# The second layer's weight prepared in the second pass and turned by transposing DMAs

## Chip, cores and metric

The kernel runs on one core of a Trainium2 chip. The metric is the device time of one execution in microseconds; several runs are given with their median. A profiled execution has its own time, and its span runs from its first to its last instruction.

## What is computed

A spiking multilayer perceptron over T = 4 time steps, B = 32 images, C = 384 channels, H = 1536 hidden channels and N = 196 positions, all float32:

```python
x = x + conv(groupnorm(x))            # conv is what stands below
h = batchnorm(x, fc2_gamma, fc2_beta) # statistics over T, B, N
h = lif(h)                            # spikes 0 or 1, over the 4 steps
h = einsum('tbcn,hc->tbhn', h, fc1_w) + fc1_b
h = batchnorm(h, fc1_gamma, fc1_beta)
h = lif(h)
out = einsum('tbhn,ch->tbcn', h, fc2_w) + fc2_b
```

The group norm runs over two neighbouring images of one time step, with all their channels and positions. `lif` keeps a state v, adds (x - v)/1.5, fires where v reaches 1 and sets v to 0 there.

## The kernel before

The images are taken in pairs, so there are G = 16 tiles of x. Each has 4 pieces (one per time step) of 128 partitions x 2 images x 3 channel groups x 196 positions, 588 KB each. There are three passes.

**First pass** (statistics of x). SP loads all 64 pieces into `x_ring`, a ring of 4 tiles, in a loop over g and t; a tile is loaded when VectorE is done with the tile four before (`x_free`). VectorE takes three `bn_stats` per piece (line 478). Between the pieces SP also loads the weights (`W_PARTS`): the first layer's in four parts behind the pieces of tile 2, the second layer's in three parts, one per group k of output channels, behind pieces (5,0), (5,1), (5,2). Each weight is scaled by a power of two per row and split into two float16 numbers, high and low, since the spikes are exact in 8 bits: ScalarE sums magnitudes (`sum_magnitudes`, line 319), VectorE makes the scales (`weight_scales`, lines 465 to 469, after tile 4 for the first weight and after tile 7 for the second), ScalarE scales (lines 326 and 332), TensorE turns 128 x 128 blocks through PSUM (lines 811 and 817), ScalarE copies each turned block out twice, once in float32 and once rounded to float16 (lines 343 and 344), and GpSimd takes their difference as the low part (line 794). The results are `w1_hi`, `w1_lo`, `w2_hi` and `w2_lo`. Nine rounds turn the first weight and twelve the second.

After the last piece a chain over VectorE, TensorE and ScalarE (lines 513 to 559) makes the factors `affine1`. TensorE starts on the first tile's spikes at line 852.

**Second pass** (first layer). A job (s, m) is one tile s and one of 12 groups m of hidden channels: TensorE does 24 matmuls (line 869) into one half of PSUM, of two. ScalarE copies that half to one of 4 slots of `stage` (`keep_hidden`, line 371) and then normalises one of the 12 parts of tile s + 2 (`normalise`, line 362). VectorE counts statistics of the slot (line 605), and does a twelfth of the next tile's LIF steps (lines 582, 586, 594). SP stores the slot to DRAM (`store_hidden`, line 234), and after m = 8 loads tile s + 5 (`reload`). `keep_hidden(j)` waits for the matmuls of job j, for the count of job j - 4 and for the store of job j - 4. TensorE may start job j + 2 when `keep_hidden(j)` is done. Lines 371 and 362 stand in one queue, ScalarE's.

**Third pass** (second layer). Hidden channels come back from DRAM, are normalised and fired, and TensorE multiplies with `w2_hi` and `w2_lo` (line 886).

Of the kernel before, what the change touches and what calls it, by code (L numbers as in the profile page):

```python
# [14 lines left out]
P = 128  # L15
# [15 lines left out]

W_PARTS = {(2, t): (0, t) for t in range(4)}
W_PARTS.update({(5, t): (1, t) for t in range(KC)})
W1_PART = HC // 4
W_SCALED = (4, 7)
RESIDS = 3
# [28 lines left out]
def spiking_mlp(nc, x, fc1_w, fc1_b, fc1_gamma, fc1_beta, fc2_w, fc2_b, fc2_gamma, fc2_beta, out):  # L65
    with ExitStack() as ctx:
# [58 lines left out]
        o += HC * C  # L125
        w2_nat = mem[:, o:o + KC * H].rearrange("p (k h) -> p k h", k=KC)
        o += KC * H
        w_turned = mem[:, o:o + 4 * 512].rearrange("p (r n) -> p r n", r=4)
# [14 lines left out]

        w_loaded = [[sem(f"w1_loaded{i}") for i in range(4)], [sem(f"w2_loaded{i}") for i in range(KC)]]
        w_summed = sem("w_summed")
        par1_loaded = sem("par1_loaded")
# [42 lines left out]

        magnitudes = spikes2_mem[:, 11 * NS:11 * NS + H]  # L190

# [12 lines left out]
        def _(sp):  # L204
            def load_piece(g, r, t):
                sp.dma_start(x_ring[:, r, t, :, :, :].rearrange("p b k n -> p b (k n)"), dram(x, t, g)  # L206
                             ).then_inc(x_loaded[r][t], 16)

            def load_tile(g, r):
                for t in range(T):  # L210
                    load_piece(g, r, t)

            for g in range(G):
                if g >= XRING:
                    sp.wait_ge(x_free, g - XRING + 1)
                for t in range(T):
                    load_piece(g, g % XRING, t)
                    if (g, t) in W_PARTS:
                        n, i = W_PARTS[g, t]
                        here, there, rows = w_part(n, i)  # L220
                        sp.dma_start(here, there).then_inc(w_loaded[n][i], 16)  # L221

# [85 lines left out]
        def _(act):  # L308
# [3 lines left out]
            def sum_magnitudes(n, i):  # L312

                here, _, rows = w_part(n, i)
                act.wait_ge(w_loaded[n][i], 16)
                for j, row in enumerate(range(rows.start, rows.stop)):
                    if n or row:
                        act.wait_ge(w_summed, n * HC + row)
                    act.activation(magnitudes[:, 0:here.shape[2]], here[:, j, :], ACT.Abs,
                                   accum_out=tiny[:, n, row:row + 1]).then_inc(w_summed, 1)  # L320
# [4 lines left out]
            for m in range(HC):  # L325
                act.activation(w1_nat[:, m, :], w1_nat[:, m, :], ACT.Copy, scale=scale1[:, 0, m:m + 1]  # L326
                               ).then_inc(w_scaled, 1)
            for i in range(KC):
                sum_magnitudes(1, i)
            act.wait_ge(w_scales, 2)  # L330
            for k in range(KC):
                act.activation(w2_nat[:, k, :], w2_nat[:, k, :], ACT.Copy, scale=scale2[:, 0, k:k + 1]
                               ).then_inc(w_scaled, 1)

            for q in range(9 + HC):
                act.wait_ge(w_transposed, q + 1)
                if q >= 4:
                    act.wait_ge(w_lo_set, q - 3)
                if q < 9:
                    cols, high = 512, w1_hi[:, q // 3, (q % 3) * 512:(q % 3 + 1) * 512]  # L340
                else:
                    cols, high = C, w2_hi[:, q - 9, :]
                act.activation(w_turned[:, q % 4, 0:cols], psum[:, q % 4, 0:cols], ACT.Copy).then_inc(w_hi_set, 1)
                act.activation(high, psum[:, q % 4, 0:cols], ACT.Copy).then_inc(w_hi_set, 1)

# [28 lines left out]
            def scale_hidden(u, i):  # L374
# [79 lines left out]
        def _(dve):  # L454
# [17 lines left out]
            for g in range(G):  # L472
                r = g % XRING
                for t in range(T):
# [6 lines left out]
                    if t == T - 1:  # L481
                        if g == W_SCALED[0]:
# [124 lines left out]

            dve.wait_ge(w_lo_set, 9 + HC)
            g, r = pair_of(0), 0
# [31 lines left out]
            for s in range(LAST - 1):  # L641
# [17 lines left out]
            for m in range(HC):  # L659
# [9 lines left out]
                elif m == 9:  # L669
                    fire1(LAST + 1)  # L670

            chain_ops = [0, 0]

# [105 lines left out]
        def _(pool):  # L779
# [6 lines left out]

            for q in range(9 + HC):
                pool.wait_ge(w_hi_set, 2 * (q + 1))
                if q < 9:
                    cols, at_w = 512, (slice(None), q // 3, slice((q % 3) * 512, (q % 3 + 1) * 512))  # L790
                    high, low = w1_hi[at_w], w1_lo[at_w]
                else:
                    cols, high, low = C, w2_hi[:, q - 9, :], w2_lo[:, q - 9, :]
                pool.tensor_tensor(low, w_turned[:, q % 4, 0:cols], high, ALU.subtract).then_inc(w_lo_set, 1)

# [7 lines left out]
        def _(pe):  # L803
            pe.wait_ge(consts_set, 3)
            for q in range(9 + HC):
                if q >= 4:
                    pe.wait_ge(w_hi_set, 2 * (q - 3))
                if q < 9:
                    pe.wait_ge(w_scaled, 4 * (q % 3 + 1))
                    for i in range(4):  # L810
                        ins = pe.transpose(psum[:, q % 4, i * P:(i + 1) * P],  # L811
                                           w1_nat[:, 4 * (q % 3) + i, q // 3:C:KC], ident[:, :])
                else:
                    pe.wait_ge(w_scaled, HC + KC)
                    m = q - 9
                    for k in range(KC):
                        ins = pe.transpose(psum[:, q % 4, k * P:(k + 1) * P], w2_nat[:, k, m * P:(m + 1) * P],
                                           ident[:, :])
                ins.then_inc(w_transposed, 1)

            pe.wait_ge(w_hi_set, 2 * (9 + HC))
            pe.wait_ge(w_lo_set, 9 + HC)

# [32 lines left out]
            for j, (s, m) in enumerate(JOBS):  # L856
# [67 lines left out]
```

## Time and profile before

| | us |
|---|---|
| median of 3 runs | 1677.85 (1677.54 to 1677.99) |
| the profiled execution | 1677.9 |
| its span | 1676.0 |
| first pass, to the end of the last `bn_stats` | 117.2 |
| start of TensorE's first product (line 852) | 131.8 |
| second pass, line 869 | busy 752.9 |
| third pass, line 886, its four groups of 1152 matmuls | busy 965.6 |

Between 131.8 us and the end TensorE is at work nearly without a gap. The span is 1.9 us below the profiled execution's own time; that difference lies around the span.

### The profile page before, as it was taken

How to read it: one execution, taken by the hardware profiler on the slowest of the kernel's cores; microseconds unless marked ns; L12 is line 12 of the kernel's file. 1: busy time of each engine (PE TensorE's matmuls, PEld its weight loads, DVE VectorE, ACT ScalarE, POOL GpSimd, SP SyncE). 2: the span in 40 equal slices, each digit the busy share in tenths (PEclk: the TensorE clock that was granted, in tenths of full speed). 3: DMA queues.
4: the chain of work that ended last, by engine and by line, in shares of the span. 5: the costliest groups of instructions: out<-in, count | busy, mean ns of one | idle time of the engine just before them, and what ended most of it. 6: DMA issues, size and time to landing. Idle time of an engine off the chain costs nothing.

```text
span 1676.0 us, 23136 instructions
## 1 busy us (share of the span) xinstructions
PE 1568.5 (94%) x9334; PEld 908.4 (54%) x9334; DVE 1376.0 (82%) x2041; ACT 829.1 (49%) x733; POOL 103.8 (6%) x89
## 2 busy tenths in 40 slices
PE   0339999999999999999999999999999999999999
PEld 0215555555555555555555555555555555555555
DVE  6898866677777778897898999998888998888881
ACT  2627555555555555464553744544554445445530
POOL 0220000000000000000000100111111001111110
PEclk9969999999999999999999999999999999999999
DMA  9975766665566666545897599999998999999965
GB/s 362 397 274 204 258 259 260 257 260 226 236 254 267 250 269 250 210 195 220 314 323 270 192 340 328 306 296 295 302 300 309 319 342 282 281 281 304 298 215 150
DMA packets 127355, 459.04 MB, mean 274 GB/s; under 512 B 13712, under 2 KB 17296, under 8 KB 127248
## 3 DMA queue, kind: packets, MB, share of 16 engines
q1 hardware_dynamic: 110496, 421.43, 65.4%
q0 software_dynamic: 16320, 36.13, 12.0%
q8 instruction: 73, 1.20, 0.3%
q14 instruction: 34, 0.28, 0.0%
q10 hardware_dynamic: 432, 0.00, 0.0%
HBM read 264.85 MB, written 192.68 MB: 273 GB/s over the span
## 4 chain that ended last, share of the span: by engine, by line
PE 83%; DVE 8%; SPq 3%; DMA 3%; ACT 2%; issue 1%; ACTq 0%; DVEq 0%
PE psum L886 44%; PE psum L869 39%; DVE mem L605 3%; DMA x_mem<-in_x 2%; SPq L206 2%; DVE spikes_mem L478 2%; ACT x_mem L378 1%; DVE lif_state L685 1%; SPq L221 1%; DVE x_mem L688 1%; DVE spikes_mem L700 1%; PE psum L852 0%; DVE h_moments L708 0%; ACT x_mem L362 0%; DMA h_spill<-mem 0%
## 5 line engine op out<-in xcount | busy, mean ns | idle before, releaser
L869 PE MATMUL psum<-mem 128*128 128x392 fp8e4 x4512 | 752.9, 328 | 2.8 <-DVE mem L594 2.1
L869 PEld LDWEIGHTS psum<-mem 128*128 128x128 f16 x4512 | 436.2, 97 | 319.3 <-DVE mem L594 2.5
L605 DVE BATCH_NORM_STATS2 mem<-mem 128x6 f32<-128x392 f32 x768 | 377.6, 555 | 159.2 <-ACT mem L371 154.2
L371 ACT ACTIVATE mem<-psum 128x1568 f32<-128x1568 f32 x188 | 277.6, 1477 | 348.1 <-PE psum L869 346.9
L378 ACT ACTIVATE x_mem<-x_mem,affine 128x1568 f32<-128x1568 f32 x192 | 310.3, 1684 | 63.2 <-DMA x_mem<-h_spill 48.5
L685 DVE SCALAR_TENSOR_TENSOR lif_state<-x_mem 128x784 f32<-128x784 f32 x288 | 269.0, 966 | 66.0 <-ACT x_mem L378 65.7
L688 DVE SCALAR_TENSOR_TENSOR x_mem<-lif_state,x_mem 128x784 f32<-128x784 f32 x288 | 267.4, 966 | 0.6
L886 PE MATMUL psum<-mem,w_hi 128*128 128x392 fp8e4 x1152 | 244.3, 328 | 0.0
L886 PE MATMUL psum<-mem,w_lo 128*128 128x392 fp8e4 x1152 | 244.2, 328 | 0.0
L886 PE MATMUL psum<-spikes_mem,w_hi 128*128 128x392 fp8e4 x1152 | 238.5, 328 | 0.9 <-ACT mem L434 0.8
L886 PE MATMUL psum<-spikes_mem,w_lo 128*128 128x392 fp8e4 x1152 | 238.4, 328 | 0.0
L434 ACT ACTIVATE mem<-psum,par,scale 128x1568 f32<-128x1568 f32 x45 | 74.3, 1652 | 294.4 <-PE psum L886 294.4
L799 POOL DMA_DIRECT2D mem<-in_x x60 | 82.4, 2150 | 1454.9 <-ACT mem L434 1454.9
L886 PEld LDWEIGHTS psum<-spikes_mem,w_hi 128*128 128x128 f16 x1152 | 111.4, 97 | 81.9 <-ACT mem L434 1.2
L886 PEld LDWEIGHTS psum<-mem,w_hi 128*128 128x128 f16 x1152 | 111.6, 97 | 80.4
L886 PEld LDWEIGHTS psum<-mem,w_lo 128*128 128x128 f16 x1152 | 111.6, 97 | 80.4
L886 PEld LDWEIGHTS psum<-spikes_mem,w_lo 128*128 128x128 f16 x1152 | 111.5, 97 | 80.6
L362 ACT ACTIVATE x_mem<-x_mem,affine 128x392 f32<-128x392 f32 x190 | 130.4, 704 | 2.1 <-DVE affine L559 2.1
L478 DVE BATCH_NORM_STATS2 spikes_mem<-x_mem 128x6 f32<-128x392 f32 x192 | 95.3, 557 | 20.2 <-DMA x_mem<-in_x 19.2
L700 DVE TENSOR_SCALAR spikes_mem<-x_mem 128x3136 fp8e4<-128x3136 f32 x48 | 83.9, 1783 | 0.4
L700 DVE TENSOR_SCALAR mem<-x_mem 128x3136 fp8e4<-128x3136 f32 x48 | 83.6, 1782 | 0.0
L811 PE MATMUL psum<-ident,mem 128*128 128x128 f32 x36 | 9.2, 433 | 69.7 <-ACT mem L326 48.4
(98 smaller groups left out, 392.8 us busy)
## 6 DMA issues: line engine op xcount, KB each, us to landing
h_spill<-mem SPq DMA_DIRECT2D x192, 784.0 KB, 3.7
x_mem<-h_spill SPq DMA_DIRECT2D x96, 1568.0 KB, 11.9
x_mem<-in_x SPq DMA_DIRECT2D x112, 588.0 KB, 11.6
mem<-in_x POOLq DMA_DIRECT2D x60, 588.0 KB, 11.5
out<-mem SPq DMA_DIRECT2D x60, 588.0 KB, 8.3
mem<-in_x SPq DMA_DIRECT2D x4, 588.0 KB, 13.2
mem<-in_L_conv_fc_w SPq DMA_DIRECT2D x4, 576.0 KB, 11.5
mem<-in_L_conv_fc_w SPq DMA_DIRECT2D x3, 768.0 KB, 15.1
```

The lines of the kernel that those rows point to most:

```text
L362: act.activation(x_ring[:, r, t, :, k, :], x_ring[:, r, t, :, k, :], ACT.Identity, scale=affine1[:, g, e:e + 1], bias=affine1[:, g, T * KC ...
L371: act.activation(stage[:, j % STAGES, :].rearrange("p (t n) -> p t n", t=T), halves[:, j % 2, :, :], ACT.Copy).then_inc(g1_read, 1)
L378: act.activation(hid[:, u % UNITS, i, :], hid[:, u % UNITS, i, :], ACT.Identity, scale=affine2[:, 0, m:m + 1], bias=affine2[:, 1, m:m + 1] ...
L434: act.activation(resid[:, n % RESIDS, :, k, :], by_sample[:, e % 2, :, :], ACT.Identity, scale=scale2[:, 1, k:k + 1], bias=par2[:, 0, k:k ...
L478: ins = dve.bn_stats(stats[:, 6 * e:6 * e + 6], x_ring[:, r, t, :, k, :])
L605: ins = dve.bn_stats(h_stats[:, m, s * T + t, :], stage[:, j % STAGES, t * PN:(t + 1) * PN])
L685: ins = dve.scalar_tensor_tensor(out=state, in0=here, scalar=1.0, in1=here, op0=ALU.is_lt, op1=ALU.mult)
L688: ins = dve.scalar_tensor_tensor(out=after, in0=state, scalar=KEEP, in1=after, op0=ALU.mult, op1=ALU.add)
L700: dve.tensor_scalar(spikes2[n % 2][:, 2 * q:2 * q + 2, :], hid[:, u % UNITS, :, :], 1.0, None, ALU.is_ge, saturate=False).then_inc(spikes2 ...
L799: pool.dma_start(resid[:, n % RESIDS, t * PAIR:(t + 1) * PAIR, :, :].rearrange("p b k n -> p b (k n)"), dram(x, t, pair_of(n)), accum_op=A ...
L869: ins = pe.matmul(halves[:, j % 2, t, :], w[:, k, m * P:(m + 1) * P], spikes1[:, s % SPIKE_RING, k, t * PN:(t + 1) * PN], start=(n == 0), ...
L886: ins = pe.matmul(by_sample[:, e % 2, t * PAIR:(t + 1) * PAIR, :], w[:, m, k * P:(k + 1) * P], spikes2[n % 2][:, m, t * PN:(t + 1) * PN], ...
```

## The change

The second layer's weight is loaded, scaled and rounded in the second pass. SP issues its three loads behind the stores m = 2, 5 and 7 of tile s = 1; the three parts lie in `spikes2_mem`, which holds the statistics of x until `affine1` is complete, and which the third pass writes next. ScalarE sums magnitudes at s = 2, m = 0, 1, 2; VectorE makes the scales at s = 2, m = 5. For each k = 0, 1, 2 there are three steps of ScalarE, four jobs apart, from (2, 8) to (5, 4): scale the part in place, round it to float16 (`w2_high`), and issue two transposing DMAs from ScalarE's own queue, which write `w2_hi` and `w2_lo` of that k in their turned place. GpSimd takes the low part before it is turned, at 1536 columns in one instruction, between the second and the third step. TensorE, the copies out of PSUM and the twelve rounds for this weight are gone. `w2_high` and `w2_low` lie in `lif2_state`; for k > 0 rounding waits for the transposing DMAs of k - 1 (`w2_turned`).

```diff
-W_PARTS.update({(5, t): (1, t) for t in range(KC)})
+W2_TILE = 1
+W2_STEPS = {(2 + (8 + 4 * i) // HC, (8 + 4 * i) % HC): i for i in range(3 * KC)}
...
                 for m in range(HC):
                     store_hidden(JOB[s, m])
+                    if s == W2_TILE and m in (2, 5, 7):
+                        sp.wait_ge(affine1_ready, 3)
+                        load_weight(1, (2, 5, 7).index(m))
                     if m == 8:
                         reload(s + 1 + XRING)
...
-            for i in range(KC):
-                sum_magnitudes(1, i)
-            act.wait_ge(w_scales, 2)
-            for k in range(KC):
-                act.activation(w2_nat[:, k, :], w2_nat[:, k, :], ACT.Copy, scale=scale2[:, 0, k:k + 1]
-                               ).then_inc(w_scaled, 1)
-
-            for q in range(9 + HC):
+
+            for q in range(9):
...
+            def split_weight2(i):
+
+                k = i // 3
+                if i % 3 == 0:
+                    act.wait_ge(w_scales, 2)
+                    act.activation(w2_nat[:, k, :], w2_nat[:, k, :], ACT.Copy, scale=scale2[:, 0, k:k + 1]
+                                   ).then_inc(w2_scaled, 1)
+                elif i % 3 == 1:
+                    act.wait_ge(w2_scaled, k + 1)
+                    if k > 0:
+                        act.wait_ge(w2_turned, 32 * k)
+                    act.activation(w2_high, w2_nat[:, k, :], ACT.Copy).then_inc(w2_high_set, 1)
+                else:
+                    act.wait_ge(w2_high_set, k + 1)
+                    act.dma_start_transpose(w2_hi[:, :, k * P:(k + 1) * P], w2_high).then_inc(w2_turned, 16)
+                    act.wait_ge(w2_low_set, k + 1)
+                    act.dma_start_transpose(w2_lo[:, :, k * P:(k + 1) * P], w2_low).then_inc(w2_turned, 16)
...
                     if JOB[s, m] >= FIRST:
                         keep_hidden(JOB[s, m])
+                    if s == W2_TILE + 1 and m < KC:
+                        sum_magnitudes(1, m)
+                    if (s, m) in W2_STEPS:
+                        split_weight2(W2_STEPS[s, m])
...
-                        if g == W_SCALED[1]:
-                            weight_scales(1, scale2, KC)
                             dve.wait_ge(par2_loaded, 48)
...
+                    if s == W2_TILE + 1 and m == 5:
+                        weight_scales(1, scale2, KC)
...
+            for k in range(KC):
+                pool.wait_ge(w2_high_set, k + 1)
+                pool.tensor_tensor(w2_low, w2_nat[:, k, :], w2_high, ALU.subtract).then_inc(w2_low_set, 1)
...
+            pe.wait_ge(w2_turned, 32 * KC)
```

The wait at the diff's end stands ahead of TensorE's third pass; VectorE has the same ahead of its LIF steps of the second layer.

SP's queue around tile 5 of the first pass, before the change (`x_mem` is the ring of x, `mem` holds the weights):

```order
L206 DMA x_mem<-in_x 128x2x588 [waits x_free]
L221 DMA mem<-in_L_conv_fc_w 128x1536
L206 DMA x_mem<-in_x 128x2x588
L221 DMA mem<-in_L_conv_fc_w 128x1536
L206 DMA x_mem<-in_x 128x2x588
L221 DMA mem<-in_L_conv_fc_w 128x1536
L206 DMA x_mem<-in_x 128x2x588
```

and SP's queue in the second pass after the change, from the end of tile 0 to the reload of tile 1 (`h_spill` is the hidden layer in DRAM, `spikes_mem` the weight's new place):

```order
L243 DMA h_spill<-mem 128x1568 [waits g1_read] x3
L274 DMA par<-in_L_conv_fc_b 128x12x1
L274 DMA par<-in_L_conv_fc_gamma 128x12x1
L274 DMA par<-in_L_conv_fc_beta 128x12x1
L243 DMA h_spill<-mem 128x1568 [waits g1_read] x3
L218 DMA spikes_mem<-in_L_conv_fc_w 128x1536 [waits affine1_ready]
L243 DMA h_spill<-mem 128x1568 [waits g1_read] x3
L218 DMA spikes_mem<-in_L_conv_fc_w 128x1536 [waits affine1_ready]
L243 DMA h_spill<-mem 128x1568 [waits g1_read] x2
L218 DMA spikes_mem<-in_L_conv_fc_w 128x1536 [waits affine1_ready]
L243 DMA h_spill<-mem 128x1568 [waits g1_read]
L213 DMA x_mem<-in_x 128x2x588 [waits spikes1_ready]
```

The three loads have left the stream of x and stand between stores.

ScalarE's queue at the jobs (3, 3) to (3, 5) of the second pass, before the change, and then at (3, 4) and (3, 5) after it (`mem<-psum` is `keep_hidden`, `x_mem<-x_mem` is `normalise`, `lif_state` holds the split weight):

```order
L371 ACTIVATE mem<-psum 128x1568 [waits h_stored3,h_counted,g1_done]
L362 ACTIVATE x_mem<-x_mem,affine 128x2x196 [waits x_loaded1_1,affine1_ready]
L371 ACTIVATE mem<-psum 128x1568 [waits h_stored0,h_counted,g1_done]
L362 ACTIVATE x_mem<-x_mem,affine 128x2x196 [waits x_loaded1_1,affine1_ready]
L371 ACTIVATE mem<-psum 128x1568 [waits h_stored1,h_counted,g1_done]
```

```order
L374 ACTIVATE mem<-psum 128x1568 [waits h_stored0,h_counted,g1_done]
L398 DMA_TRANSPOSE w_hi<-lif_state 128x12x128 [waits w2_high_set]
L400 DMA_TRANSPOSE w_lo<-lif_state 128x12x128 [waits w2_low_set]
L365 ACTIVATE x_mem<-x_mem,affine 128x2x196 [waits x_loaded1_1,affine1_ready]
L374 ACTIVATE mem<-psum 128x1568 [waits h_stored1,h_counted,g1_done]
```

Each transposing DMA is one instruction, and the pair stands between a copy out of PSUM and the next.

## Rows read from the trace of the kernel before

**Rows 1.** The page's head: the span, and each engine's busy time, share, instructions.

```profile
span 1676.0 us, 23136 instructions
PE 1568.5 (94%) x9334; PEld 908.4 (54%) x9334; DVE 1376.0 (82%) x2041; ACT 829.1 (49%) x733; POOL 103.8 (6%) x89
```

**Rows 2.** The span in 40 slices of 42 us, busy tenths of TensorE.

```profile
PE   0339999999999999999999999999999999999999
```

**Rows 3.** Line groups, 236 to 776 us: count, busy us, mean ns, idle before.

```profile
L869 PE MATMUL psum<-mem 128*128 128x392 fp8e4 x3241 | 540.5, 328 | 0.0
...
L371 ACT ACTIVATE mem<-psum 128x1568 f32<-128x1568 f32 x135 | 199.4, 1477 | 254.3 <-PE psum L869 254.3
```

**Rows 4.** Waits from 147 to 780 us: total us, times, longest.

```profile
ACT mem L371 <- DMA h_spill<-mem: 1.3, 1, 1.3
```

**Rows 5.** Windows: start:end, us; PE, PEld, DVE, ACT, POOL busy; PEclk, DMA share, GB/s.

```profile
60.00:70.00 10.00, 0.00 (x0) 0.00 (x0) 9.61 (x24) 1.62 (x2) 0.00 (x0) 1.00 1.04 394
...
105.00:113.00 8.00, 1.63 (x4) 0.58 (x5) 7.72 (x16) 0.00 (x0) 0.00 (x0) 0.50 1.01 386
```

**Rows 6.** DMA issues up to 118 us: count, KB each, median us to landing.

```profile
x_mem<-in_x SPq DMA_DIRECT2D x64, 588.0 KB, 12.5
...
mem<-in_L_conv_fc_w SPq DMA_DIRECT2D x3, 768.0 KB, 15.1
```

**Rows 7.** Timeline of VectorE in the first pass: start, us, instruction, [idle before].

```profile
47.10 1.50 DVE L478 BATCH_NORM_STATS2 spikes_mem<-x_mem 128x6 f32<-128x392 f32 x3 [1.12 <-DMA x_mem<-in_x]
50.50 1.51 DVE L478 BATCH_NORM_STATS2 spikes_mem<-x_mem 128x6 f32<-128x392 f32 x3 [1.89 <-DMA x_mem<-in_x]
53.91 13.69 DVE L478 BATCH_NORM_STATS2 spikes_mem<-x_mem 128x6 f32<-128x392 f32 x27 [1.91 <-DMA x_mem<-in_x]
67.52 0.15 DVE L465 TENSOR_SCALAR tiny<-tiny 128x3 f32<-128x3 f32 x1
...
68.43 0.17 DVE L487 TENSOR_SCALAR beta<-par 128x3 f32<-128x3 f32 x1
68.64 35.56 DVE L478 BATCH_NORM_STATS2 spikes_mem<-x_mem 128x6 f32<-128x392 f32 x72
```

**Rows 8.** Timeline from 93 to 175 us: the end of the statistics, the first product.

```profile
105.20 12.04 DVE L478 BATCH_NORM_STATS2 spikes_mem<-x_mem 128x6 f32<-128x392 f32 x24 [1.00 <-DMA x_mem<-in_x]
...
131.76 16.09 PE L852 MATMUL psum<-mem 128*128 128x392 fp8e4 x96 [1.85 <-DVE mem L621]
```

**Rows 9.** Timeline of ScalarE in the second pass.

```profile
372.22 1.48 ACT L371 ACTIVATE mem<-psum 128x1568 f32<-128x1568 f32 x1 [1.92 <-PE psum L869]
373.59 0.70 ACT L362 ACTIVATE x_mem<-x_mem,affine 128x392 f32<-128x392 f32 x1
376.22 1.48 ACT L371 ACTIVATE mem<-psum 128x1568 f32<-128x1568 f32 x1 [1.92 <-PE psum L869]
```

**Rows 10.** Line groups by shape up to 118 us, the weights' preparation.

```profile
L332 ACT ACTIVATE mem<-mem,scale 128x1536 f32<-128x1536 f32 x3 | 4.5, 1565 | 13.0 <-DVEq L470 13.0
L319 ACT ACTIVATE spikes_mem<-mem 128x1536 f32<-128x1536 f32 x3 | 4.4, 1478 | 0.2
...
L319 ACT ACTIVATION_READ_ACCUMULATOR spikes_mem<-mem 128x1 f32 x15 | 2.8, 186 | 0.0
```

**Rows 11.** Line 794 (GpSimd's subtraction): ns min/median/max, first and last start.

```profile
L794 POOL TENSOR_TENSOR w_lo<-mem,w_hi x12: 913/920/922, 84.0 to 93.6; 128x384 f16<-128x384 f32 x12
L794 POOL TENSOR_TENSOR mem<-mem x9: 1147/1155/1161, 73.9 to 82.9; 128x512 f16<-128x512 f32 x9
```

**Rows 12.** Line 265, three loads of 128 x 12 single elements: time in SP's queue.

```profile
L265 SPq DMA_DIRECT2D par<-in_L_conv_fc_b x1: 462/462/462, 182.0 to 182.0; - x1
L265 SPq DMA_DIRECT2D par<-in_L_conv_fc_gamma x1: 2124/2124/2124, 182.5 to 182.5; - x1
L265 SPq DMA_DIRECT2D par<-in_L_conv_fc_beta x1: 2854/2854/2854, 184.7 to 184.7; - x1
```

**Rows 13.** Line 234, 60 stores of 784 KB from 180 to 420 us.

```profile
DMA to landing us min/median/max: 3.2/3.6/10.6
```

More of the change, by code:

```diff
@@ L30 @@
 UNITS = 6
-W_PARTS = {(2, t): (0, t) for t in range(4)}
-W_PARTS.update({(5, t): (1, t) for t in range(KC)})
+W_PARTS = {(2, t): t for t in range(4)}
 W1_PART = HC // 4
-W_SCALED = (4, 7)
+W_SCALED = 4
+W2_TILE = 1
+W2_STEPS = {(2 + (8 + 4 * i) // HC, (8 + 4 * i) % HC): i for i in range(3 * KC)}
 RESIDS = 3
@@ L125, in spiking_mlp @@
         o += HC * C
-        w2_nat = mem[:, o:o + KC * H].rearrange("p (k h) -> p k h", k=KC)
-        o += KC * H
+        w2_nat = spikes2_mem[:, 0:KC * H].rearrange("p (k h) -> p k h", k=KC)
+        w2_high, w2_low = (lif2_state[:, :, :].rearrange("p c n -> p (c n)")[:, i * H // 2:(i + 1) * H // 2].bitcast(F16)
+                           for i in range(2))
         w_turned = mem[:, o:o + 4 * 512].rearrange("p (r n) -> p r n", r=4)
@@ L144, in spiking_mlp @@
         w_loaded = [[sem(f"w1_loaded{i}") for i in range(4)], [sem(f"w2_loaded{i}") for i in range(KC)]]
+        w2_scaled = sem("w2_scaled")
+        w2_high_set = sem("w2_high_set")
+        w2_low_set = sem("w2_low_set")
+        w2_turned = sem("w2_turned")
         w_summed = sem("w_summed")
@@ L188, in spiking_mlp @@
         stored = [sem(f"stored{r}") for r in range(RESIDS)]
-        magnitudes = spikes2_mem[:, 11 * NS:11 * NS + H]
+        magnitudes = [spikes2_mem[:, 11 * NS:11 * NS + C], lif2_state[:, :, :].rearrange("p c n -> p (c n)")[:, 0:H]]
         def w_part(n, i):
@@ L207, in load_piece, with load_weight @@
                              ).then_inc(x_loaded[r][t], 16)
+            def load_weight(n, i):
+                here, there, _ = w_part(n, i)
+                sp.dma_start(here, there).then_inc(w_loaded[n][i], 16)
             def load_tile(g, r):
@@ L218, in _ @@
                     if (g, t) in W_PARTS:
-                        n, i = W_PARTS[g, t]
-                        here, there, rows = w_part(n, i)
-                        sp.dma_start(here, there).then_inc(w_loaded[n][i], 16)
+                        load_weight(0, W_PARTS[g, t])
             def reload(s):
@@ L318, in sum_magnitudes @@
                         act.wait_ge(w_summed, n * HC + row)
-                    act.activation(magnitudes[:, 0:here.shape[2]], here[:, j, :], ACT.Abs,
+                    act.activation(magnitudes[n], here[:, j, :], ACT.Abs,
                                    accum_out=tiny[:, n, row:row + 1]).then_inc(w_summed, 1)
@@ L338, in _ @@
                     act.wait_ge(w_lo_set, q - 3)
[L339 to L344, printed above, removed]
+                act.activation(w_turned[:, q % 4, :], psum[:, q % 4, :], ACT.Copy).then_inc(w_hi_set, 1)
+                act.activation(w1_hi[:, q // 3, (q % 3) * 512:(q % 3 + 1) * 512], psum[:, q % 4, :], ACT.Copy
+                               ).then_inc(w_hi_set, 1)
             act.wait_ge(consts_set, 4)
@@ L606, in count_hidden @@
                 ins.then_inc(h_counted, 1)
-            dve.wait_ge(w_lo_set, 9 + HC)
+            dve.wait_ge(w_lo_set, 9)
             g, r = pair_of(0), 0
@@ L670, in _ @@
                     fire1(LAST + 1)
+            dve.wait_ge(w2_turned, 32 * KC)
             chain_ops = [0, 0]
@@ L785, in _ @@
             pool.memset(eps[:, 0:1], EPS).then_inc(consts_set, 1)
-            for q in range(9 + HC):
+            for q in range(9):
                 pool.wait_ge(w_hi_set, 2 * (q + 1))
[L789 to L794, printed above, removed]
+                at_w = (slice(None), q // 3, slice((q % 3) * 512, (q % 3 + 1) * 512))
+                pool.tensor_tensor(w1_lo[at_w], w_turned[:, q % 4, :], w1_hi[at_w], ALU.subtract).then_inc(w_lo_set, 1)
+            for k in range(KC):
+                pool.wait_ge(w2_high_set, k + 1)
+                pool.tensor_tensor(w2_low, w2_nat[:, k, :], w2_high, ALU.subtract).then_inc(w2_low_set, 1)
             for n in range(G - 1):
@@ L804, in _ @@
             pe.wait_ge(consts_set, 3)
-            for q in range(9 + HC):
+            for q in range(9):
                 if q >= 4:
                     pe.wait_ge(w_hi_set, 2 * (q - 3))
[L808 to L818, printed above, removed]
+                pe.wait_ge(w_scaled, 4 * (q % 3 + 1))
+                for i in range(4):
+                    ins = pe.transpose(psum[:, q % 4, i * P:(i + 1) * P],
+                                       w1_nat[:, 4 * (q % 3) + i, q // 3:C:KC], ident[:, :])
                 ins.then_inc(w_transposed, 1)
-            pe.wait_ge(w_hi_set, 2 * (9 + HC))
-            pe.wait_ge(w_lo_set, 9 + HC)
+            pe.wait_ge(w_hi_set, 2 * 9)
+            pe.wait_ge(w_lo_set, 9)
             def stay_busy(count):
```

2 lines of the change are left out of this document (1 added, 1 removed).

## The prediction

> **What bounds the kernel now.** I read the page's head and slices first, then the line groups and waits of each pass, then the timelines where the change cuts in. TensorE is busy for 1568.5 of 1676.0 us [rows 1], and the slices show where the rest is: the first three, some 125 us, hold almost all of its idle time [rows 2]. From 131.76 us, where the first product starts [rows 8], it runs on. Between 236 and 776 us, most of the second pass, line 869 has 3241 matmuls with 0.0 us of idle time before them, while ScalarE's copy at line 371 waits 254.3 us for TensorE [rows 3]. So there are two regimes. Up to 131.76 us the end moves with the statistics of x. After it the end moves with TensorE alone, and whatever the change puts on other engines there is free until TensorE waits.
>
> The first pass goes at the pace of the transfers: their share is full and they move 394 GB/s at 60 to 70 us, and still 386 at 105 to 113 us [rows 5]. VectorE keeps up only just: it is 96% busy there (9.61 of 10 us), and after 72 instructions in a row it waits 1.00 us for a piece of x at 105.20 us [rows 5, 7, 8].
>
> **What leaves the first pass.** Three loads of 768 KB [rows 6], 2.36 MB. At 394 GB/s [rows 5] they take 2.36 MB / 394 GB/s = 5.99 us from the stream in which the pieces of x come. VectorE shows the same from its side: it waits 1.12, 1.89 and 1.91 us ahead of the three pieces that follow the loads, 4.92 us [rows 7]. The scales of the second weight go too, from 67.52 us to the next operation at 68.43 us, 0.91 us [rows 7]; the last small operation stays. VectorE's own sum is 5.83 us. The next limit decides between the two sums. Without the loads VectorE would reach the piece of 105.20 us 5.83 us sooner, and the transfers bring it 5.99 us sooner, so the 1.00 us wait there stays at some 0.84 us, and the transfers remain the limit; the last 24 instructions, 12.04 us, follow as before [rows 8]. I take 5.9 us for the end of the statistics. The range of this term is 5.0 to 6.3: the lower end lets VectorE lose some of it in new short waits such as the 1.00 us, the upper adds the spread of the rate.
>
> The chain from the last statistics to the first product has no part of the weight in it, so it moves as it is. ScalarE's 15 instructions of 1.5 us and 24 copies for this weight, TensorE's 36 turns and GpSimd's 12 subtractions were beside that stream, not on it: GpSimd's last one starts at 93.6 us [rows 11], 24 us before the statistics end. Taking them away is worth nothing by itself.
>
> **What comes into the second pass.** One job lasts 4.00 us (372.22 to 376.22). In it ScalarE has a copy of 1.48 us and a normalisation of 0.70 us, and waits 1.92 us for TensorE [rows 9]. A further operation of up to 1.92 us does not even move the next copy. Beyond that there are the two halves of PSUM: the copy of job j may end as late as the end of job j + 1, which is 4.00 - 1.48 = 2.52 us after it ends now. So TensorE waits only for what exceeds 1.92 + 2.52 = 4.44 us between two copies, and since ScalarE is then back in step within a few jobs, each such place is counted by itself.
>
> - Sums of magnitudes, three, in three jobs running: 1.48 us and 0.19 us to read the sum [rows 10], 1.67 us. It is under 1.92, no cost. If that cover failed, three times the excess would add up, but there is 4.44 us ahead of TensorE.
> - Scaling, three at 1.57 us, and rounding, three at about 1.5 us by the 1.48 of a pass over 1536 columns [rows 10]: each is alone in its job and under 1.92. No cost.
> - Scales on VectorE, 0.91 us [rows 7], once. Beside its copies VectorE waits for ScalarE in the second pass, and a tile's spikes are made a tile ahead. No cost.
> - GpSimd's subtraction: 1155 ns at 512 columns and 920 at 384 [rows 11], so 1.84 ns a column and, estimated, 1155 + 1024 x 1.84 = 3.04 us at 1536. It has four jobs, 16 us. No cost; the same holds if it and VectorE slow each other to twice that.
> - Loads on SP: three of 768 KB, 2.0 us of the transfers each, between stores that land 3.6 us after issue, at worst 10.6 [rows 13]. A slot of `stage` is wanted again four jobs after its copy began: 16.0 us less 1.5 for the copy leaves 14.5, so 3.9 us in hand at worst. The third load stands one store ahead of the reload and is through within its job. Only one copy of 147 to 780 us waited for a store at all, 1.3 us [rows 4], and TensorE did not. No cost. Behind the loads in SP's queue stand only such stores and the reload.
> - **The transposing DMAs** are the open term: six, two in a row in ScalarE's queue behind a copy, with a normalisation and the next copy behind them. No row shows one. What counts is how long a pair keeps the queue. From below: a DMA that finds room in its queue takes 0.46 us to issue [rows 12], 0.9 us for the pair. The nearest row: the three parameter loads are 128 x 12 pieces each, and a transposing DMA moves 128 rows in 12 blocks, 1536 pieces of 256 bytes; the first kept SP for 0.46 us, the next for 2.12 and 2.85 us, since the queue was full with the one before [rows 12]. So a pair is 0.46 + 2.85 = 3.3 us. From above, if each of the 12 blocks were issued as a DMA of its own: 24 x 0.46 = 11.1 us. I take 3.3, the row that is nearest in shape; it is under 4.44, so TensorE does not wait, by 1.1 us. For k = 1 and 2 the rounding also waits for the pair before, issued 8 jobs or 32 us earlier; the parameter loads landed after about 6 us.
>
> What says most against the 3.3 us is a price of another kind, for which no row stands. The Trainium skill (VectorE: DVE Perf Modes, The three transpose paths) gives a DMA transpose of 128 x 128 in bf16 as 1309 ns against 390 on TensorE. Twelve such blocks would be an estimated 15.7 us for each DMA, 31.4 for a pair. If the queue were kept for that long, TensorE would wait 27 us three times and the time would be about 1753. The skill's Advanced Engine Details and Errata, X-Bar Transpose (TRN2), says the opposite, that such DMAs are as fast as others; at the 394 GB/s of this trace a pair would then be 2.0 us and free.
>
> **The sum.** The profiled execution took 1677.9 us, its span 1676.0. Less 5.9 us it is 1672.0, its span 1670.1. The median of the runs shown is 1677.85, no different. Forecast: 1672.0, with its own range of 1671.2 to 1673.0.
>
> **The rivals.**
> - Block by block (slower). The queue of ScalarE is kept for 11.1 us by a pair. TensorE waits 11.1 - 4.44 = 6.7 us at each of (3, 4), (4, 4), (5, 4), 20 us: 1672 + 20 = 1692. If the pair starts under the copy ahead of it, 1.4 us less each, 1688. It decides from 4.44 + 5.9 / 3 = 6.4 us for a pair; above it the change loses. For it: the 12 blocks stand in the instruction, and the growth from 0.46 to 2.85 us shows that a queue can hold its engine. Against it: the 1536 pieces of a parameter load were issued by one instruction. Chance 0.18.
> - Small pieces (slower, by far). A turned row is written in runs shorter than 256 bytes, and the pieces are several times as many. The parameter loads cost (2.12 + 2.85) / 2 / 1536 = 1.6 ns a piece in a full queue [rows 12]; with eight times the pieces a DMA is 19.9 us and a pair some 40, so TensorE waits 35 us three times: about 1778. The 31.4 us by the skill's page fall into this case. Chance 0.10.
> - A partial hold, of 4.44 to 6.4 us for a pair: 1672 to 1678. Chance 0.12, half of it within 0.2%.
> - The gain is cut short in the first pass or given back in small waits of the second, stores behind loads among them, 1 to 4 us: 1673 to 1676. Chance 0.08, half of it within 0.2%.
> - The forecast: 0.52.
>
> **The numbers.** 0.2% of this time is 3.4 us, about what a measurement can tell from no change. Faster by more: 0.52 + 0.06 + 0.04 = 0.62. Within it: 0.10, and 0.01 from the edge of the first rival, 0.11. Slower: 0.27. The range goes from 1671.0 to 1693.0: it holds all but the small pieces and a little at the low end, and is wide because the one term with no row decides the sign.
>
> **What would show it.** In the profile after, the last `bn_stats` ends near 111.3 us and the first product starts near 125.9, with the waits of 1.12, 1.89 and 1.91 us gone and the late one of about 1 us still there. In the second pass line 869's successor has no new idle time; the two transposing DMAs show in ScalarE's queue with under 4.4 us together, and each copy after a pair starts less than 2.5 us late. The prediction is wrong if a pair keeps ScalarE's queue above 4.4 us, if a copy waits for a store or for `w2_turned`, or if VectorE, and not the transfers, sets the end of the statistics.

## The result, and the profile after

| | before | after |
|---|---|---|
| median, 9 runs each | 1677.95 us (1677.51 to 1679.68) | 1673.57 us (1671.71 to 1674.22) |
| ratio, 95% interval | | 0.997 [0.9961, 0.9978] |
| profiled execution / its span | 1677.9 / 1676.0 | 1673.88 / 1672.1 |

The change gains 4.4 us, 0.26%. The forecast was 1672.0, a gain of 5.9 us, so the median lies 1.6 us above it. Two of the nine runs of after lie at 1671.7 and 1671.8, the other seven between 1673.25 and 1674.22. This split is the main subject below.

The page of after begins as follows (its head, then engines; [rows 1] answer to it).

```profile
span 1672.1 us, 23019 instructions
PE 1560.0 (93%) x9298; PEld 905.3 (54%) x9298; DVE 1382.9 (83%) x2041; ACT 822.5 (49%) x712; POOL 98.1 (6%) x80
```

TensorE is still the bound. In the first pass, VectorE's timeline of after (start, us, instruction, idle before), which answers to [rows 7, 8]:

```profile
44.91 56.92 DVE L503 BATCH_NORM_STATS2 spikes_mem<-x_mem 128x6 f32<-128x392 f32 x114
102.79 9.04 DVE L503 BATCH_NORM_STATS2 spikes_mem<-x_mem 128x6 f32<-128x392 f32 x18 [0.96 <-DMA x_mem<-in_x]
111.87 0.49 DVE L536 TENSOR_TENSOR spikes_mem<-spikes_mem 128x192 f32<-128x192 f32 x1
```

The waits of 1.12, 1.89 and 1.91 us are gone, 114 statistics follow each other, and the late wait is 0.96 us where it was 1.00; it stands ahead of the last 18 statistics and no longer of the last 24. The statistics end at 102.79 + 9.04 = 111.83 us, 5.4 earlier than before (105.20 + 12.04 = 117.24).

ScalarE's timeline of after at (3, 4), with its queue (ACTq); [rows 9] answer to it:

```profile
290.53 1.48 ACT L374 ACTIVATE mem<-psum 128x1568 f32<-128x1568 f32 x1 [1.93 <-PE psum L888]
290.53 1.52 ACTq L398 DMA_TRANSPOSE w_hi<-lif_state  x1
292.10 3.86 ACTq L400 DMA_TRANSPOSE w_lo<-lif_state  x1
296.06 0.71 ACT L365 ACTIVATE x_mem<-x_mem,affine 128x392 f32<-128x392 f32 x1 [4.05 <-issue]
296.68 1.46 ACT L374 ACTIVATE mem<-psum 128x1568 f32<-128x1568 f32 x1
298.04 0.70 ACT L365 ACTIVATE x_mem<-x_mem,affine 128x392 f32<-128x392 f32 x1
298.64 1.46 ACT L374 ACTIVATE mem<-psum 128x1568 f32<-128x1568 f32 x1
300.00 0.71 ACT L365 ACTIVATE x_mem<-x_mem,affine 128x392 f32<-128x392 f32 x1
302.54 1.48 ACT L374 ACTIVATE mem<-psum 128x1568 f32<-128x1568 f32 x1 [1.83 <-PE psum L888]
```

The open term is settled here. The pair keeps the queue for 1.52 + 3.86 = 5.4 us, but it begins with the copy (both start at 290.53 us), not behind it. The next copy starts at 296.68 and not at 294.53, 2.15 us late, inside the 2.52 us that TensorE grants; three copies later ScalarE is back in step. The line groups of after from 230 to 769 us say the same of TensorE, [rows 3]:

```profile
L888 PE MATMUL psum<-mem 128*128 128x392 fp8e4 x3235 | 539.5, 328 | 0.0
```

So 5.4 us were gained by 126.4 us (the first product starts at 126.36 against 131.76), nothing was lost at the transposing DMAs, and by 770 us the copies run 5.7 us ahead of before: 0.3 us more. In the trace of before, TensorE's weight load waits 0.5 us, once, for the copy that itself waits 1.3 us for a store [rows 4]; after the change neither wait occurs. That this is the 0.3 us was not tried. Yet the span is shorter by 3.9 us only. The rest went at one place. TensorE's timeline of before:

```profile
790.39 84.22 PE L869 MATMUL psum<-mem 128*128 128x392 fp8e4 x504 [2.08 <-DVE mem L594]
```

and of after:

```profile
784.72 85.89 PE L888 MATMUL psum<-mem 128*128 128x392 fp8e4 x504 [2.08 <-DVE mem L617]
```

Both wait 2.08 us for VectorE's spikes of tile 15, and then do the same 504 matmuls, which take 1.67 us more in after. Windows of after (columns as in [rows 5]) show why:

```profile
784.00:786.00 2.00, 1.28 (x6) 0.63 (x7) 2.00 (x5) 0.15 (x1) 0.00 (x0) 0.78 0.54 226
786.00:788.00 2.00, 2.00 (x8) 0.95 (x7) 0.54 (x2) 0.00 (x0) 0.00 (x0) 0.50 1.02 298
788.00:790.00 2.00, 2.00 (x12) 1.11 (x11) 0.00 (x0) 0.00 (x0) 0.00 (x0) 0.87 0.99 370
```

The granted clock is 0.50 from 786 to 788 us, the 1.2 GHz level, and by the three windows about 3.4 us pass at that level in all. From 784.70 to 785.00 us it is still 1.00, so here the clock fell only after the matmuls had started again. In the trace of before the same place keeps 1.00:

```profile
788.00:790.00 2.00, 0.30 (x2) 0.00 (x0) 2.00 (x1) 1.48 (x1) 0.00 (x0) 1.00 0.26 104
790.00:792.00 2.00, 1.61 (x10) 0.99 (x11) 2.00 (x5) 0.00 (x0) 0.00 (x0) 1.00 0.74 298
```

The gap is the kernel's, before and after. What the runs had to tell is whether the change makes the clock fall there.

### The profile page after: what moved, and what is told of

Read it like the earlier page. It is cut to its first block, busy times and chain, and to the rows that moved or that the text cites. A ratio compares the mean times of both kernels' runs of the same rounds, so it can differ in the third digit from the quotient of the medians.

```text
span 1672.1 us, 23019 instructions
## 1 busy us (share of the span) xinstructions
PE 1560.0 (93%) x9298; PEld 905.3 (54%) x9298; DVE 1382.9 (83%) x2041; ACT 822.5 (49%) x712; POOL 98.1 (6%) x80
## 3 DMA queue, kind: packets, MB, share of 16 engines
q10 hardware_dynamic: 9840, 2.36, 0.9%
## 4 chain that ended last, share of the span: by engine, by line
PE 85%; DVE 7%; SPq 3%; DMA 2%; ACT 1%; issue 1%; DVEq 0%; ACTq 0%
PE psum L907 44%; PE psum L888 40%; SPq L213 3%; DVE mem L628 3%; DMA x_mem<-in_x 2%; PE psum L871 1%; ACT x_mem L381 1%; DVE lif_state L712 1%; DVE x_mem L715 1%; DVE spikes_mem L503 1%; DVE spikes_mem L727 1%; DVE h_moments L735 0%; SPq L218 0%; DVE mem L617 0%; PE psum L853 0%
## 5 line engine op out<-in xcount | busy, mean ns | idle before, releaser
L907 PEld LDWEIGHTS psum<-spikes_mem,w_lo 128*128 128x128 f16 x1152 | 111.5, 97 | 80.6
L825 POOL DMA_DIRECT2D mem<-in_x x60 | 77.9, 2014 | 1173.4 <-ACT mem L459 1173.4
L605 DVE SCALAR_TENSOR_TENSOR mem<-x_mem 128x588 f32<-128x588 f32 x96 | 76.6, 838 | 0.0
```

Of the source, the lines that this page charges most:

```text
L605: ins = dve.scalar_tensor_tensor(out=state, in0=here, scalar=1.0, in1=here, op0=ALU.is_lt, op1=ALU.mult)
L825: pool.dma_start(resid[:, n % RESIDS, t * PAIR:(t + 1) * PAIR, :, :].rearrange("p b k n -> p b (k n)"), dram(x, t, pair_of(n)), accum_op=A ...
L907: ins = pe.matmul(by_sample[:, e % 2, t * PAIR:(t + 1) * PAIR, :], w[:, m, k * P:(k + 1) * P], spikes2[n % 2][:, m, t * PN:(t + 1) * PN], ...
```

## The experiments

Theory: the whole effect of the change is the 2.36 MB that left the stream of x, about 5.9 us; TensorE's clock may or may not fall after the gap of 2.08 us, in either kernel, and that is the 1.7 us between forecast and median. Rivals: the gain comes from the preparation that left the other engines; the change itself costs 1.7 us in the second pass.

### The loads put back

```diff
                     if (g, t) in W_PARTS:
                         load_weight(0, W_PARTS[g, t])
+                    if g == 5 and t < KC:
+                        sp.dma_start(w2_unused[:, t:t + 1, :], w_part(1, t)[1]).then_inc(unused_loaded, 16)
```

> The changed kernel, and in the first pass the three loads of the second weight once more, at their old place behind pieces (5,0), (5,1), (5,2), into words that nothing reads; 2.36 MB of useless transfer, all else as changed. Theory that the gain is the 2.36 MB in the stream of x: the waits of about 2 us ahead of the next three pieces are back, the end of the statistics moves from 111.8 to about 117.5 us, and the time to 1673.6 + 5.7 = 1679.3, or 1677.6 if TensorE's clock does not fall after its 2.08 us gap near 785 us. Rival, that the gain came from the work taken off ScalarE, TensorE, GpSimd and VectorE: 1673.6 to 1674.5.

Measured: 1678.6 us (1677.06 to 1679.27, 11 runs), against before 1679.21 us of 15 runs on that chip, ratio 0.9997 [0.9988, 1.0006]. VectorE's timeline of this run:

```profile
46.58 1.50 DVE L510 BATCH_NORM_STATS2 spikes_mem<-x_mem 128x6 f32<-128x392 f32 x3 [0.89 <-DMA x_mem<-in_x]
49.98 1.51 DVE L510 BATCH_NORM_STATS2 spikes_mem<-x_mem 128x6 f32<-128x392 f32 x3 [1.90 <-DMA x_mem<-in_x]
53.42 53.38 DVE L510 BATCH_NORM_STATS2 spikes_mem<-x_mem 128x6 f32<-128x392 f32 x105 [1.93 <-DMA x_mem<-in_x]
107.72 9.04 DVE L510 BATCH_NORM_STATS2 spikes_mem<-x_mem 128x6 f32<-128x392 f32 x18 [0.92 <-DMA x_mem<-in_x]
```

The three waits are back, the statistics end at 116.76 us, and nearly all of the gain is gone, though all the preparation is still in the second pass. The runs again lie in two groups, five from 1677.06 to 1677.60 and six from 1678.60 to 1679.27. Their medians, 1677.51 and 1679.08, are 5.7 and 5.4 us above those of the changed kernel, lower group against lower and upper against upper, and 0.3 and 0.5 us below those of before (the table further down has both). So 5.4 to 5.7 of the 5.9 us are the transfers'. Where the remaining 0.3 to 0.5 us come from was not tried; VectorE's scales, 0.91 us, are out of the first pass here too, and the statistics end 0.5 and 0.7 us sooner than in the two profiles with the old preparation (117.24 and 117.42).

### Twice the transposing DMAs

```diff
                     act.wait_ge(w2_low_set, k + 1)
                     act.dma_start_transpose(w2_lo[:, :, k * P:(k + 1) * P], w2_low).then_inc(w2_turned, 16)
+                    act.dma_start_transpose(w2_spare[:, :, 0:P], w2_high).then_inc(w2_turned, 16)
+                    act.dma_start_transpose(w2_spare[:, :, P:2 * P], w2_low).then_inc(w2_turned, 16)
```

> The changed kernel with four transposing DMAs in a row for each k in place of two (the second two write a spare array), so ScalarE's queue is kept for about 2 x 5.4 = 10.8 us three times. Theory with the pair starting under the copy ahead of it: TensorE is free up to 4.44 + 1.48 = 5.9 us of hold, so it waits 10.8 - 5.9 = 4.9 us at each place, 14.7 us in all: 1673.6 + 14.7 = 1688.3. Rival, free only up to 4.44 us after the copy, as the prediction counted it: 6.4 us at each place, 19.1: 1692.7. If the hold grows faster than in proportion because the queue is full, each more.

Measured: 1693.49 us (1690.83 to 1694.37, 4 runs), ratio 1.0088 [1.0074, 1.0101]. ScalarE's queue, first all four of k = 0, then the first and the last of k = 1 and k = 2, and TensorE's timeline behind each of the three places:

```profile
290.36 1.52 ACTq L399 DMA_TRANSPOSE w_hi<-lif_state  x1
291.92 3.83 ACTq L401 DMA_TRANSPOSE w_lo<-lif_state  x1
295.78 2.23 ACTq L402 DMA_TRANSPOSE w_spare<-lif_state  x1
298.04 3.15 ACTq L403 DMA_TRANSPOSE w_spare<-lif_state  x1
...
345.19 2.51 ACTq L399 DMA_TRANSPOSE w_hi<-lif_state  x1
...
352.83 1.89 ACTq L403 DMA_TRANSPOSE w_spare<-lif_state  x1
...
398.83 1.45 ACTq L399 DMA_TRANSPOSE w_hi<-lif_state  x1
...
406.95 1.56 ACTq L403 DMA_TRANSPOSE w_spare<-lif_state  x1
```

```profile
303.42 49.73 PE L891 MATMUL psum<-mem 128*128 128x392 fp8e4 x288 [5.10 <-ACT mem L375]
356.95 49.84 PE L891 MATMUL psum<-mem 128*128 128x392 fp8e4 x288 [3.80 <-ACT mem L375]
410.74 390.76 PE L891 MATMUL psum<-mem 128*128 128x392 fp8e4 x2328 [3.95 <-ACT mem L375]
```

The holds are 10.83 us (290.36 to 301.19), 9.53 (345.19 to 354.72) and 9.68 (398.83 to 408.51), and TensorE waits 5.10, 3.80 and 3.95 us, 12.9 in all. The difference is 5.73 us at each of the three places. So this is the hold that TensorE grants, close to 5.9 and not to 4.44: it counts from the start of the copy. The time rose more than the waits: the span by 1690.9 - 1672.1 = 18.8 us. TensorE's stretches show the rest. In the changed kernel 24 matmuls take 4.002 us (640.35 us for 3840). By that the 288, 288 and 2328 matmuls behind the three waits would take 48.0, 48.0 and 388.2 us; they take 1.7, 1.8 and 2.5 us more, 6.1 in all. Windows of this run right behind the first wait:

```profile
303.00:305.00 2.00, 1.58 (x5) 0.73 (x6) 1.60 (x4) 2.00 (x3) 0.00 (x0) 0.55 0.45 188
305.00:307.00 2.00, 2.00 (x9) 0.98 (x8) 2.00 (x4) 0.93 (x2) 0.00 (x0) 0.60 0.99 405
```

The clock is down here too, after a wait of 5.10 us, and behind the other two waits it stands at 0.50 from 358 to 361 us and from 410 to 415. The slower of my two expectations in time, 1692.7, came close to the median, but for the wrong reason: its waits were 19.1 us where 12.9 were measured. The difference between 18.8 and 12.9, 5.9 us, is the clock, near the 6.1 of the stretches. Both profiles also hold one fall behind the gap of 2.08 us (85.89 us for the 504 matmuls in each), which drops out of the difference.

### The gap filled with matmuls

```diff
                     pe.wait_ge(g1_read, j - 1 - FIRST)
+                if (s, m) == (G - 1, 0):
+                    for i in range(12):
+                        pe.matmul(halves[:, j % 2, 0, :], w1_hi[:, 0, 0:P], spikes1[:, (s - 1) % SPIKE_RING, 0, 0:PN],
+                                  start=True, stop=True)
+                if m == 0 or s >= LAST:
+                    pe.wait_ge(spikes1_ready, s + 1)
```

> The changed kernel; ahead of job (15, 0), where TensorE waits 2.08 us for VectorE's spikes, TensorE does 12 matmuls of 0.163 us (2.0 us) whose result is overwritten. Theory that the missing 1.65 us is TensorE's clock, which stood at 0.50 after that gap: the spikes still come at the same time, the clock stays at 1.00, and the time is 1673.6 - 1.7 = 1671.9, in all runs. Rival, that the 1.65 us have another cause in the second half of the second pass (contention with transfers, a late store): 1673.6, no change.

Measured: 1671.78 us (1671.62 to 1672.08, 5 runs), ratio 0.9961 [0.9949, 0.9974]. All five runs lie within 0.5 us. Windows of this run:

```profile
784.00:786.00 2.00, 1.91 (x13) 0.93 (x11) 2.00 (x5) 0.04 (x1) 0.00 (x0) 1.00 0.61 251
786.00:788.00 2.00, 2.00 (x14) 1.16 (x13) 0.44 (x1) 0.00 (x0) 0.00 (x0) 1.00 1.01 295
```

Useful work starts no sooner, but the clock stays at 1.00, and no run lies near 1673.6. Five runs by themselves say little, since the changed kernel can keep its clock in five of five with the gap open (its repeat, below); all runs without the gap are counted together there.

### The gap taken away, in the changed kernel

```diff
             for i in range(END_JOBS):
+                if i == LIF1_OPS // 2:
+                    fire1(G - 1)
                 count_hidden(LAST * HC + i)
                 if i < LIF1_OPS // 2:
                     lif1(G - 1, 2 * i)
                     lif1(G - 1, 2 * i + 1)
-                elif i == LIF1_OPS // 2:
-                    fire1(G - 1)
```

> The changed kernel with VectorE's last spikes of the first layer (tile 15) made ahead of the statistics of job (14, 2) and not behind them. They are ready about 2.6 us sooner, TensorE's gap of 2.08 us goes, and with it the fall of its clock. Theory: 1673.6 - 2.1 - 1.6 = 1669.9, all runs alike. Rival, where the 1.65 us have nothing to do with the gap: 1673.6 - 2.1 = 1671.5. If the statistics that now come 2.6 us later hold ScalarE's copies, part of it is lost again.

Measured: 1669.55 us (1669.33 to 1669.68, 5 runs), ratio 0.9947 [0.9935, 0.996]. TensorE's timeline has no gap near 785 us:

```profile
775.82 24.34 PE L888 MATMUL psum<-mem 128*128 128x392 fp8e4 x145
```

1671.78 - 1669.55 = 2.2 us is the gap itself, and no run of the five lies 1.7 us above the others. This is the best version.

### The gap taken away, in the kernel before

The same edit on the kernel before.

> The kernel before, with VectorE's last spikes of the first layer (tile 15) made ahead of the statistics of job (14, 2). Its gap of 2.08 us goes. Theory: 1677.6 - 2.1 = 1675.5 in all runs, one group in place of two, and 5.9 us above the same edit on the changed kernel (1669.55). Rival, that the two groups have another cause: two groups 1.9 us apart stay.

Measured: 1675.49 us (1674.94 to 1675.85, 11 runs), ratio 0.9984 [0.9975, 0.9993]. One group. With the gap out of both kernels, the change is worth 1675.49 - 1669.55 = 5.9 us.

### The changed kernel once more

> The changed kernel once more, on the same chip as the others of this call and beside the kernel before. In the last call the 15 runs of the kernel before lay in two groups, 1677.2 to 1678.0 and 1679.2 to 1679.8 us. Theory that either kernel's clock may fall or not after the 2.08 us gap near 785 us: each single run lies near 1671.8 or near 1673.6, and like groups differ by 5.9 us between the two kernels. Rival, that the change itself makes the clock fall: all runs near 1673.6.

Measured: 1671.8 us (1671.41 to 1672.16, 5 runs), ratio 0.9962 [0.9949, 0.9974]. All five, the profiled one too, are in the group near 1671.8. Its timeline at the gap:

```profile
783.95 84.22 PE L888 MATMUL psum<-mem 128*128 128x392 fp8e4 x504 [2.09 <-DVE mem L617]
```

The same kernel has the same gap and no fall: 84.22 us for the 504 matmuls, as before the change. Together with the first nine runs:

| | clock kept: runs, median | clock fell: runs, median |
|---|---|---|
| before, 40 runs | 27, 1677.77 (1677.16 to 1678.08) | 13, 1679.56 (1679.21 to 1679.84) |
| after, 14 runs | 7, 1671.79 (1671.41 to 1672.16) | 7, 1673.72 (1673.25 to 1674.22) |
| difference | 5.98 | 5.84 |

That a single run belongs to the group by its clock was seen in the profiled runs; for the others it is read from the time. The rival that the change makes the clock fall is out in its plain form: it fell in 13 of 40 runs of before, and not in 7 of 14 of after. Whether the change makes a fall more frequent is not shown either way: in the first nine runs of each it fell in one of before and in seven of after, and in the five of this repeat in none.

That the fall comes with the gap is shown by all runs together. With the gap it fell in 13 of 40 (before), 7 of 14 (after), 6 of 11 (the loads put back) and, from the two experiments that follow, 2 of 6 and 0 of 5: 28 of 76 (twice the transposing DMAs, with its longer waits, is left out). With the gap filled or taken away it fell in 0 of 5, 0 of 5 and 0 of 11: none of 21.

### The two transposing DMAs of a k apart

```diff
-W2_STEPS = {(2 + (8 + 4 * i) // HC, (8 + 4 * i) % HC): i for i in range(3 * KC)}
+W2_STEPS = {(2 + (8 + 3 * i) // HC, (8 + 3 * i) % HC): i for i in range(4 * KC)}
...
-                else:
+                elif i % 4 == 2:
                     act.wait_ge(w2_high_set, k + 1)
                     act.dma_start_transpose(w2_hi[:, :, k * P:(k + 1) * P], w2_high).then_inc(w2_turned, 16)
+                else:
                     act.wait_ge(w2_low_set, k + 1)
```

> The changed kernel with the two transposing DMAs of a k three jobs apart in place of one behind the other, and the steps three jobs apart. Theory that the second one was kept long (3.84 us against 1.5) only since the first still filled the queue: each of the six takes about 1.5 us, all of it under the copy of 1.48 us ahead of it, the copies behind are not late at all, and the time is that of the changed kernel (1671.8 or 1673.6 per run), since TensorE waited for neither. Rival, that the low part costs more for itself: it still takes 3.8 us.

Measured: 1672.47 us (1671.97 to 1673.76, 6 runs), ratio 0.9966 [0.9954, 0.9979]. Four runs lie from 1671.97 to 1672.63 and two, at 1673.45 and 1673.76, in the upper group. The transposing DMAs of k = 0 and k = 1 in its queue:

```profile
282.27 1.52 ACTq L398 DMA_TRANSPOSE w_hi<-lif_state  x1
294.28 2.47 ACTq L401 DMA_TRANSPOSE w_lo<-lif_state  x1
330.30 1.43 ACTq L398 DMA_TRANSPOSE w_hi<-lif_state  x1
342.30 1.46 ACTq L401 DMA_TRANSPOSE w_lo<-lif_state  x1
```

The low part's takes 1.4 to 2.5 us when it stands alone and 2.8 to 3.9 behind the other, so it is the queue still filled by the first that holds the second, as with the parameter loads [rows 12]. One of the six took 2.47 us and not the 1.5 expected, and in the changed kernel one of the three for the high part took 2.50; why is open. The time is no better: TensorE had waited for neither.

### One microsecond more in the first pass

```diff
+                    if (g, t) == (G - 2, T - 1):
+                        for i in range(2):
+                            dve.bn_stats(tiny[:, 9 + i // 2, 6 * (i % 2):6 * (i % 2) + 6], x_ring[:, r, t - 1, :, 0, :])
```

> The changed kernel with two more statistics of 128 x 392 on VectorE ahead of piece (14, 3), results unused, 2 x 0.50 = 1.0 us on the path of the first pass. Theory: every run 1.0 us later, in the two groups 1672.8 and 1674.6. Rival, that the moment of the gap decides whether the clock falls: all runs in one of them. If the wait for a piece of x hides the two, no change.

Measured: 1672.4 us (1672.28 to 1672.74, 5 runs), ratio 0.9966 [0.9953, 0.9978]. 0.6 us above the repeat of the changed kernel and not 1.0. VectorE's timeline of this run, and below it that of the repeat from the same wait on:

```profile
102.39 1.50 DVE L506 BATCH_NORM_STATS2 spikes_mem<-x_mem 128x6 f32<-128x392 f32 x3 [0.98 <-DMA x_mem<-in_x]
103.88 1.04 DVE L503 BATCH_NORM_STATS2 tiny<-x_mem 128x6 f32<-128x392 f32 x2
104.84 7.10 DVE L506 BATCH_NORM_STATS2 spikes_mem<-x_mem 128x6 f32<-128x392 f32 x15
```

```profile
102.02 9.04 DVE L503 BATCH_NORM_STATS2 spikes_mem<-x_mem 128x6 f32<-128x392 f32 x18 [0.97 <-DMA x_mem<-in_x]
```

From the end of the late wait to the last statistic it is 111.94 - 102.39 = 9.55 us here and 9.04 in the repeat. So two statistics more cost 0.51 us, half of their own 1.0. The 15 statistics behind them follow each other every 0.47 us (7.10 / 15), where in the repeat it is 0.50 (9.04 / 18): VectorE had been waiting for each piece of x by a little, too little to show as idle time, and once it was late the pieces were there. The last possibility of the expectation, that the wait for x hides the two, came half true. (The first product starts 0.9 us later than in the repeat, 126.45 against 125.58; 0.37 of that was there before the two instructions, at 102.39 against 102.02.) All five runs kept the clock; with five runs that says little about the moment of the gap. What makes the clock fall in one run and not in the next stays open.

## Why the prediction was right, and what in it was not

- **The first pass, 5.9 us: right in size and mechanism.** 5.4 in the first pair of profiles. The statistics end at 117.24 and 117.42 us in the profiles of before and its variant, and at 111.83, 111.06, 111.66, 111.58, 111.73 and 111.35 us (the changed kernel, its repeat, twice the transposing DMAs, the turns apart, the gap filled, the gap taken away). The means are 117.3 and 111.5, a difference of 5.8. Like groups of runs differ by 5.84 to 5.98. That the transfers stay the limit, with a late wait of some 0.84 us, was right: 0.96 was measured. VectorE had more in hand than the 96% of [rows 5] suggest: the statistics follow each other every 0.47 us where the pieces are there and every 0.50 in the stream (the last experiment).
- **Preparation on other engines free: right within some tenths.** Putting the loads back alone took 5.4 to 5.7 of the 5.9 us away. One count was wrong, and nothing hung on it: ScalarE's instructions of 1.5 us for this weight are six by [rows 10], three scalings and three sums; the 15 are the reads of the sums of both weights.
- **Small steps in the second pass at no cost: right for the end.** The sums left ScalarE 0.46 us of wait in a job, where 1.92 - 1.67 = 0.25 was estimated. One cover was much thinner than thought, that of GpSimd's subtraction, below.
- **The transposing DMAs: no wait of TensorE was right, both numbers behind it were off.** I took 3.3 us for a pair and it is 5.4. That is above the 4.4 us that the prediction itself named as the sign of being wrong, and by its threshold of 4.44 us it would have been 0.9 to 1.0 us of wait, three times. It was not, since the threshold left out that the pair begins with the copy ahead of it (I had this only as 1.4 us less in a rival); the measured one is 5.73. So TensorE's not waiting came of two misses that cancelled, a hold 2.1 us too short and a threshold 1.3 us too low, with 0.3 us in hand where 1.1 was claimed. In this step the forecast was lucky. Of the first DMA I had 0.46 us by an empty queue's issue, and it is 1.5: a transposing DMA costs more to issue than the loads of 1536 pieces. The second, 2.85 us by the row, is 3.84.
- **The two prices from the Trainium skill.** From the figure of the Trainium skill (VectorE: DVE Perf Modes, The three transpose paths) the prediction estimated 15.7 us for each DMA, and took a hold as long; the DMA landed 4.1 us (high) and 6.7 us (low, median) after its issue, and a pair held the queue for 5.4. By the Trainium skill (Advanced Engine Details and Errata, X-Bar Transpose (TRN2)) such DMAs are as fast as others; the 786 KB of a pair landed within some 8 us of the first issue (1.57 to the second issue and 6.7), about 100 GB/s, stores beside them, where loads of x ran at 394. Neither figure is this kernel's: the measured ones, 5.4 us of hold and 4.1 and 6.7 us to landing, lie between.
- **The sum.** 1672.0 is the time of the runs whose clock stayed up (1671.79). The step that failed is the claim that from 131.76 us on TensorE "runs on", with a time that follows from its waits alone: TensorE's gap of 2.08 us near 785 us costs either 2.1 or 3.8 us, by its clock, and I gave this no term, in the sum or in the narrow range of 1671.2 to 1673.0. The gap stands in the trace of before, at 788.3 us; the rows that the claim rests on end at 776 us [rows 3] and 780 [rows 4]. The median of 1673.57 is outside that narrow range and inside the wide one.
- **The rivals.** Block by block and small pieces did not occur. The partial hold did, by its condition: 5.4 us lies between 4.44 and 6.4; its cost did not, since the bound of 4.44 was too low. The median lies in the times of that rival and of the small losses (1673 to 1676) for another reason than either gave, the clock. A hold above the threshold was tried with twice the DMAs: slower by 0.88%.

## What to carry to other kernels

In a pass that is bound by transfers, bytes that are needed only later are worth their transfer time if they move behind it, whatever happens to the work that goes with them; put them back alone to see which of the two it was. A DMA issue in an engine's queue costs from the instruction ahead of it, and a second one behind it waits for the first to drain: compare the hold with the time from the start of the last instruction that someone waits for. If the runs of a kernel lie in two groups under 2 us apart, look for a short TensorE gap in a long busy stretch: here removing it was worth its length, 2.2 us, and the 1.7 us of the clock's fall in the runs that had it. Read the whole trace for such gaps, not only the window where the change cuts in.

## What the runs showed of the hardware that I had not expected

- After a TensorE gap of 2.08 us in hundreds of microseconds of matmuls the granted clock fell to the 1.2 GHz level in some runs and not in others of one kernel. Once down it cost 1.67 us (85.89 against 84.22 us). After gaps of 5.10, 3.80 and 3.95 us, in one profile, the stretches behind were 1.7, 1.8 and 2.5 us longer than at 4.002 us for 24 matmuls. With the gap filled or removed none of 21 runs lies in the upper group, with it 28 of 76. The Trainium skill (TensorE: Matmul & The Clock Gate, Part 1: The HAM clock gate) says that the lower level is the default and that activity releases it. The windows of two profiles fit that, 0.50 behind the gap and 1.00 where it was filled; but the repeat of the changed kernel kept 1.00 behind the same gap.
- One of VectorE's two-input operations nearly stands still beside GpSimd's subtraction of 1536 columns. The timeline of after at the first one (start, us):

```profile
277.44 3.10 POOL L820 TENSOR_TENSOR lif_state<-spikes_mem,lif_state 128x1536 f16<-128x1536 f32 x1 [215.49 <-ACT lif_state L395]
277.91 3.94 DVE L605 SCALAR_TENSOR_TENSOR mem<-x_mem 128x588 f32<-128x588 f32 x2
```

  The pair of operations takes 3.94 us where it takes 1.43 elsewhere. Three of the 96 at this line took 3.25 to 3.26 us against a median of 0.764, the three that met one of GpSimd's three subtractions. With the turns apart the subtractions fell where VectorE had no such operation: none of the 96 took over 0.772 us. GpSimd's 3.10 us (estimated 3.04) were not lengthened; with the turns apart they were 3.10 as well. Three times 2.5 us went out of VectorE's idle time ahead of line 628, which fell from 128.4 to 121.0 us over some 540 us of the second pass, so it cost nothing here. In the first pass the same kind of subtraction, 1.15 us each, ran beside `bn_stats` (one input), and these took 0.55 to 0.57 us as everywhere.
